# Token scan: the sums of both lengths as one VectorE operation of 64 columns, and their two scans as one of 64 places

**Profile.** One profiled execution on the slowest core, in us unless ns is written; L12 is line 12 of the kernel. 1 busy time (PEld: TensorE's weight loads), 2 busy tenths in 40 slices (PEclk: granted clock), 3 DMA queues, 4 the chain that ended last, 5 costly groups with the idle time before them and its releaser, 6 DMA issues. The chain is left out here.

```text
span 10560.3 us, 147885 instructions
## 1 busy us (share of the span) xinstructions
PE 8427.3 (80%) x27422; PEld 4571.6 (43%) x27422; DVE 8619.8 (82%) x54498; ACT 5292.3 (50%) x32214; POOL 0.2 (0%) x4
## 2 busy tenths in 40 slices
PE   6888576735888888888888888888888888888887
PEld 5753333322444444444444444444444444444442
DVE  4543444467999999999999999999999999999994
ACT  2222233312555565555655555655555655556551
POOL 0000000000000000000000000000000000000000
PEclk7778688867999999999999999999999999999998
DMA  0000000000000000000000000000000000000000
GB/s 24 0 16 1 5 6 9 6 2 22 17 17 25 17 17 17 17 23 19 17 17 17 17 25 17 17 17 17 17 25 17 17 17 17 25 17 17 17 9 11
DMA packets 22048, 164.94 MB, mean 16 GB/s; under 512 B 5742, under 2 KB 10134, under 8 KB 12246
## 3 DMA queue, kind: packets, MB, share of 16 engines
q1 hardware_dynamic: 17803, 152.03, 3.7%
q10 hardware_dynamic: 3403, 4.59, 0.1%
HBM read 154.50 MB, written 2.11 MB: 15 GB/s over the span
## 5 line engine op out<-in xcount | busy, mean ns | idle before, releaser
L1719 PE MATMUL scan_carr<-top_constants 128*128 128x512 f32 x12288 | 5780.3, 606 | 0.0
L1719 PEld LDWEIGHTS scan_carr<-top_constants 128*128 128x128 f32 x12288 | 2180.3, 191 | 1958.8 <-issue 1958.8
L1715 PE MATMUL scan_carr<-scan_hist,top_constants 128*128 128x32 f32 x4096 | 837.3, 287 | 1190.3 <-DVE scan_hist L1860 1190.3
L1712 PEld LDWEIGHTS scan_carr<-top_constants 128*128 128x128 f32 x4096 | 778.9, 190 | 1048.8 <-issue 1048.8
L1715 PEld LDWEIGHTS scan_carr<-scan_hist,top_constants 128*128 128x128 f32 x4096 | 609.4, 188 | 1417.6 <-DVE scan_hist L1860 1417.6
L1728 ACT ACTIVATE scan_t<-scan_rec 128x16 f32<-128x16 f32 x2048 | 442.2, 216 | 1175.2 <-DVE scan_rec L1858 1161.5
L1761 ACT ACTIVATE scan_in_act<-scan_to_act 128x16 f32<-128x16 f32 x2048 | 344.1, 168 | 953.5 <-DVE scan_to_act L1825 953.5
L1823 DVE TENSOR_TENSOR scan_pairs<-scan_to_dve,scan_units 128x32 f32<-128x32 f32 x4096 | 591.8, 186 | 126.8
L1748 ACT ACTIVATE scan_to_dve<-scan_to_act 128x16 f32<-128x16 f32 x2048 | 344.1, 168 | 680.2 <-DVE scan_to_act L1812 680.2
L1712 PE MATMUL scan_carr<-top_constants 128*128 128x32 f32 x4096 | 623.9, 234 | 69.9 <-PEq L54 69.9
L1812 DVE TENSOR_TENSOR_SCAN scan_to_act<-scan_power 128x48 f32<-128x48 f32 x2048 | 546.0, 267 | 23.9
(11 more groups left out here) (635 smaller groups left out, 13947.0 us busy)
## 6 DMA issues: line engine op xcount, KB each, us to landing
scan_rows<-recurrence_rows SPq DMA_DIRECT2D x64, 2048.0 KB, 7.1
l2a_packed<-in_L_attn SPq DMA_DIRECT2D x8, 774.5 KB, 4.3
top_constants<-in_constants SPq DMA_DIRECT2D x1, 2239.0 KB, 10.9
l0f_w<-in_L_ffn_W SPq DMA_DIRECT2D x1, 2048.0 KB
l0f_w<-in_L_ffn_W ACTq DMA_DIRECT2D x1, 2048.0 KB
mod_w<-in_L_wmod SPq DMA_DIRECT2D x4, 384.0 KB, 4.7
l0a_w_in<-in_L_attn_W_in SPq DMA_DIRECT2D x1, 1160.0 KB, 5.4
top_x<-in_x ACTq DMA_DIRECT2D x1, 1024.0 KB, 10.1
```

The costliest lines, as they stand in the source:

```text
L1712: nc.tensor.matmul(carr[s % 2][:, 0:32], c.mean, c.eps32, start=True, stop=False)
L1715: nc.tensor.matmul(carr[s % 2][:, 0:32], c.mean, hist[b][:, r].rearrange("p c n -> p (c n)"), start=False, stop=True).then_inc(carrier, 1)
L1719: nc.tensor.matmul(carr[(s + 1) % 2][:], c.mean, c.square, start=True, stop=True)
```

**Timings so far.**

| quantity | value |
|---|---|
| time, median of 3 runs | 10564.21 us (10553.69 to 10568.5) |
| profiled execution: time, span | 10562.29 us, 10560.3 us |
| busy VectorE | 8619.8 us (82%) |
| busy TensorE | 8427.3 us (80%) |
| busy ScalarE | 5292.3 us (50%) |
| mean granted TensorE clock | 0.939 of full speed |

**Task.**

```python
def step(h, inp):
    x_t, dt_t, B_t, C_t, xr_t = inp
    h_carrier = h.mean(axis=1)
    T = jnp.cos((c_phase(xr_t) - c_phase(h_carrier)) / 2.0) ** 2
    alpha = jnp.exp(dt_t[..., None] * A_neg)
    expo = 1.0 + (1.0 - alpha) * KAPPA * (1.0 - T[:, None, :])
    mag, ph = (c_mag(h), c_phase(h))
    cmag = jnp.minimum(jnp.exp(expo * jnp.log(mag + 1e-08)), 10.0)
    h = from_polar(cmag, ph)
    Bx = B_t[:, None, :, :] * (dt_t * x_t)[:, :, None, None]
    h = h + Bx
    h = from_polar(jnp.tanh(c_mag(h)), c_phase(h))
    y_t = jnp.einsum('bnc,bdnc->bd', C_t, h)
    return (h, y_t)
_, ys = jax.lax.scan(step, h0, xs)
```

**Change tried.** The tile `pairs` is laid out anew: row 0 holds the factors of both lengths and row 1 their summands, 64 places each and shifted by one place, in place of one row for each length. One addition of 64 columns writes m + u·D of both lengths to factors and summands, one scan of 64 places makes both lengths in one PSUM tile, and ScalarE waits for that one scan ahead of both logarithms. The other operations and their order are unchanged.

```diff
-        pairs = st.sb("pairs", P, 2, 64)
+        pairs = st.sb("pairs", P, 2, 66)
...
-        c2, w, s_floor = to_act[:, 0:SN], to_act[:, 16:64], to_act[:, 64:96]
-        v2, s_dir = to_act2[:, 0:SN], to_act2[:, 32:64]
+        c2, w, lengths = to_act[:, 0:SN], to_act[:, 16:64], to_act[:, 64:128]
+        v2, s_floor, s_dir = to_act2[:, 0:SN], lengths[:, 0:32], lengths[:, 32:64]
...
+        length_pairs = pairs[:, :, 1:65].rearrange("p j (k n t) -> p j k n t", k=2, t=2)
...
-                    act.wait_ge(s_ready, 2 * s + 1)
+                    act.wait_ge(s_ready, s + 1)
                     nc.scalar.activation(lg, odd(s_floor), ACT.Ln, bias=1e-8).then_inc(lg_ready, 1)
-                    act.wait_ge(s_ready, 2 * s + 2)
                     nc.scalar.activation(lgd, odd(s_dir), ACT.Ln, bias=1e-36).then_inc(lgd_ready, 1)
...
-                    nc.vector.tensor_tensor(pairs[:, :, 33:64:2], units[:, :, 1], units[:, :, 1],
+                    nc.vector.tensor_tensor(length_pairs[:, 1, :, :, 1], units[:, :, 1], units[:, :, 1],
                                             ALU.mult).then_inc(cross_ready, 1)
                     dve.wait_ge(mag_ready, s + 1)
-                    for k in range(2):
-                        twice = pairs[:, k, 1:63].rearrange("p (j r) -> p j r", j=2)[:, :, 0:31:2]
-                        nc.vector.tensor_tensor(twice, over(mag, 2), over(units[:, k, 0], 2), ALU.add).then_inc(p_ready, 1)
-                    dve.wait_ge(p_ready, 2 * s + 1)
-                    nc.vector.tensor_tensor_scan(s_floor, pairs[:, 0, 0:32], pairs[:, 0, 32:64], 0.0, ALU.mult,
-                                                 ALU.add).then_inc(s_ready, 1)
-                    dve.wait_ge(p_ready, 2 * s + 2)
-                    nc.vector.tensor_tensor_scan(s_dir, pairs[:, 1, 0:32], pairs[:, 1, 32:64], 0.0, ALU.mult,
+                    nc.vector.tensor_tensor(length_pairs[:, :, :, :, 0], over(over(mag, 2), 2), over(units[:, :, 0], 2),
+                                            ALU.add).then_inc(p_ready, 1)
+                    dve.wait_ge(p_ready, s + 1)
+                    nc.vector.tensor_tensor_scan(lengths, pairs[:, 0, 0:64], pairs[:, 1, 1:65], 0.0, ALU.mult,
                                                  ALU.add).then_inc(s_ready, 1)
```

**Estimate beforehand.** The prediction took one chain of dependent results through ScalarE to set each step: 12 of 32 steps lose 105 ns, 20 about 70 ns, mean 83 ns times 2048 steps, 170 us, giving 10735 us, range 10650 to 10805.

**After the run.** The edit cost 1.2% of the run time.

The changed kernel takes 10693.67 us (median of 4, 10691.74 to 10700.55) against 10564.99 us before: ratio 1.0125, 95% interval 1.0107 to 1.0142. It is 129 us slower, a small difference but one clear of the noise, with 4096 VectorE instructions fewer (54498 to 50402).

The account below looks back on a forecast made before the run.

Parts of the forecast that it names:

- The mechanism: In each step one chain of dependent results through ScalarE sets the time; the two removed VectorE instructions ran in its shadow.
- e2s: Second Exp on ScalarE's chain, after lg and smag and ahead of den; claimed to move back with lg by about 105 ns.
- The delay of the logarithm: Ahead of lg on ScalarE: addition about 35 ns later, scan 70 ns more, so lg moves about 105 ns back.
- The scan's price: First scan on VectorE: about 2.2 ns for each place, so 64 places take about 302 ns, 70 ns more.
- what other work hides: Other VectorE work before den hides about 30 ns, so 20 of 32 steps lose about 70 ns and 12 lose 105 ns.
- The way to "not slower": VectorE's own queue releases den in most steps, so two instructions fewer pay: about 10560 us; faster 0.04, same 0.06.

**Why the time rose, and where the prediction was off.**

**The main cause.** The change is 129 us (1.2%) slower because the first logarithm of each step (lg on ScalarE, on the chain of dependent results) has to wait for an addition of 64 columns and a scan of 64 places (226 and 300 ns) where it waited for 32 and 32 (192 and 232 ns). Before, it needed only the first addition and the first scan; the second pair served only the direction's logarithm, which is not last. The wait of ScalarE ahead of lg grew by 207.9 us in all, 102 ns for a step. Of this 80.3 us was given back, since in 20 of 32 steps other work of VectorE, done for other steps, had already held up den, VectorE's next operation on the chain.

**The mechanism was predicted, and held in the changed kernel.** The prediction said that one chain sets each step, that the removed instructions had been in the shadow of the first pair, and that ScalarE's last result (e2s) releases den. In the changed kernel den starts 0.03 us after the end of e2s in every step. In the kernel before that holds for the 12 of 32 steps with one drive operation; in the other 20 VectorE's own queue released den, later. With the addition alone joined the kernel took 10634.77 us (69 us slower than before); with the scan alone joined, so that it had to wait for both additions, it took 10822.12 us, slower than the whole change though it has one VectorE instruction a step more than that and one fewer than before. The times follow how late the first length is ready, and not the count of instructions.

**The delay of the logarithm was sized well.** The prediction put the addition at +35 ns and the scan at +70 ns, 105 ns together; the first addition grew by 34 ns, the scan by 67 ns, and the logarithm moved by 102 ns. The scan's price was carried from 32 and 48 places to 64 along a straight line, and the traces show the line: 232, 267 and 300 ns, 2.1 ns for each place. The Trainium skill, "DVE: opcode table, instruction layouts, handler registers and perf-mode slots", section "6. Datapath and trigger behaviour", says that the built-in scan runs at half throughput. Read as one place in two cycles, with the 0.96 GHz that the Trainium skill gives in "VectorE: DVE Perf Modes", section "Specifications", that makes an estimate of 2.08 ns for each place; the measured 2.1 ns agree.

**The mis-sized term was what other work hides.** The prediction took it that steps with two drive operations (VectorE's work for later steps in 10 of every 32 steps) hide about 30 ns of the delay, "or a little more", as the steps with 256 columns of other work do. Steps with a reduction, expo or product hid 26 to 39 ns (they grew by 0.065 to 0.078 us, where steps with a single drive operation grew by 0.104 us), as said; steps with two drives hid 96 ns: they went from 3.840 to 3.848 us. With 10 of 32 steps at 8 ns and not 70, the sum falls by 640 x 62 ns = 40 us, from the 170 us that were forecast to 130; measured were 129. This is nearly all of the 41 us by which the forecast of 10735 us was too high. No row that the prediction rests on is of such a step: in one, den comes 0.97 us after the scan and 0.13 us after the end of e2s. With the second drive left out, the kernel before took 10507.28 us and the changed one 10695.76 us: the loss rises to 188 us, and the changed kernel gains nothing from the work left out, since its chain is later than VectorE's other work in every step.

**The way to "not slower" had half a truth in it.** It said that VectorE's own queue, not the chain, releases den in most steps. Before the change it did so in 20 steps of 32: 0.10 us later than the chain would have in the 10 with two drives, and 0.04 us later in the 10 with a product, a reduction or an expo. But two instructions fewer shortened that queue by little: from the start of the first addition to the next independent operation VectorE took 0.48 us before and 0.47 us after. The chain moved by 102 ns and was then the later of the two in every step.

**What to carry to other kernels.**

Joining two operations makes the consumer of the first result wait for both: on a chain of dependent steps, price it by when the first result is ready, not by the busy time or the count of instructions removed. Then look at every kind of step, since slack differs between them: here 10 of 32 steps took the delay for almost nothing, and leaving them out of the reading cost the estimate 40 us of 170. The idle time of the waiting engine, summed for each of its waits in both traces, gives the account directly: +207.9 us at one wait, -80.3 us at the next.

**What the runs showed of the hardware that was not expected.**

Independent VectorE operations overlap so far that joining them saved almost no time on the engine. One step before the change (L1823 the two additions, L1825 and L1828 the two scans, L1830 the next independent operation):

```profile
6023.37 0.29 DVE L1823 TENSOR_TENSOR scan_pairs<-scan_to_dve,scan_units 128x32 f32<-128x32 f32 x2
...
6023.59 0.23 DVE L1825 TENSOR_TENSOR_SCAN scan_to_act<-scan_pairs 128x32 f32<-128x32 f32 x1
6023.73 0.21 DVE L1828 TENSOR_TENSOR_SCAN scan_to_act<-scan_pairs 128x32 f32<-128x32 f32 x1
6023.85 0.18 DVE L1830 TENSOR_TENSOR scan_gu<-scan_un,scan_to_dve 128x32 f32<-128x32 f32 x1
```

And one after it (L1822 the addition, L1825 the scan, L1827 the next independent operation):

```profile
6007.62 0.23 DVE L1822 TENSOR_TENSOR scan_pairs<-scan_to_dve,scan_units 128x64 f32<-128x64 f32 x1
...
6007.88 0.30 DVE L1825 TENSOR_TENSOR_SCAN scan_to_act<-scan_pairs 128x64 f32<-128x64 f32 x1
6008.08 0.17 DVE L1827 TENSOR_TENSOR scan_gu<-scan_un,scan_to_dve 128x32 f32<-128x32 f32 x1
```

In the means over all steps the two additions of 32 columns start 0.11 us apart, though they take 0.19 and 0.18 us; the two scans of 32 places start 0.14 us apart, though the first takes 0.232 us; and the joined scan of 64 holds up the next operation for 0.21 us of its 0.30 us. So the four instructions held VectorE for 0.48 us before the next one could start, and the two that replaced them for 0.47 us. Part of the latter is a wait: the joined scan starts 0.26 us after its addition, which takes 0.226 us, and VectorE has nothing to do in between, where before the second addition ran while the first scan waited.
